# Half of one batch element's values projected in the first attention instead of the second

## The edit

Half 0 of the values (heads 0 to 7) of the first batch element, 13 tiles, becomes a job `v1` of the first attention: from unit 13 of its second batch element on, one tile in every third unit. VectorE copies it to an own tensor, `sh.v[0]`. GpSimd splits what it needs (half of the value weights, the first context) first. The layer between the attentions projects seven tiles of half 1 in place of seven of half 0. In the second attention half 1 has six tiles left, three before the first step and one each in steps 2, 4 and 6.

To make room, the key and query operands of the first attention become four buffers each in place of eight, so a group of the second batch element waits for the same group of the first. One query job moves to unit 2 of the second batch element. The layernorm's result lies in a buffer of exponentials.

```diff
+    VALUES_FROM, VALUES_EVERY = NT, 3
...
     for g in range(G):
-        place(("q", 1, g), 0, 3 * NT - 4 + 3 * g)
+        place(("q", 1, g), 0, 3 * NT - 4 + 3 * g) if g < G - 1 else place(("q", 1, g), 1, 2)
...
+    for t in range(NT):
+        place(("v1", t), 1, VALUES_FROM + VALUES_EVERY * t)
...
-        k_op = [[sb(f"k_op{b}_{g}", [P, SK], F16) for g in range(G)] for b in range(B)]
-        q_op = [[sb(f"q_op{b}_{g}", [P, HG, SQ], F16) for g in range(G)] for b in range(B)]
+        k_op = [sb(f"k_op{g}", [P, SK], F16) for g in range(G)]
+        q_op = [sb(f"q_op{g}", [P, HG, SQ], F16) for g in range(G)]
...
+                if b:
+
+                    sp.wait_ge(s_score, 2 * NT * ((b - 1) * G + g + 1))
...
+                if b:
+
+                    pool.wait_ge(s_score, 2 * NT * ((b - 1) * G + g + 1))
...
-            preparations = [*b2_parts(), mask_1, ones] + [before(i) for i in range(E0)]
-            for b in range(B):
-                for c in range(NC):
-                    preparations += split_ctx(b, c)
+            preparations = split_w1(sh.wv1, wkv1_in[:, INNER:], 0)
+            for c in range(NC):
+                preparations += split_ctx(0, c)
+            preparations += [*b2_parts(), mask_1, ones] + [before(i) for i in range(E0)]
+            for c in range(NC):
+                preparations += split_ctx(1, c)
...
+                elif j[0] == "v1":
+                    s0, r = KT[j[1]]
+                    pe.wait_ge(s_prep, values_ready(j[1] // 4))
+                    for i, (x, y) in enumerate(PASSES):
+                        mm = nc.tensor.matmul(bk_[0:r, :], sh.ctx16[0][x][:, s0:s0 + r], sh.wv1[y][:, 0:BANK],
+                                              start=(i == 0), stop=(i == 2))
...
+                elif j[0] == "v1":
+                    r = KT[j[1]][1]
+                    ins = nc.vector.tensor_copy(sh.v[0][0:r, j[1], :], bk_[0:r, :])
...
-    v_left = [("v", 0, 0, t) for t in range(V_EARLY + 3, NT)]
+    v_left = [("v", 0, 1, t) for t in range(V_EARLY + 3, NT)]
     for n, j in enumerate(v_left):
-        extra[n // 2].append(j)
+        extra[2 + 2 * n].append(j)
     PER = U // 2
-    for n, (b, half) in enumerate(((0, 1), (1, 0), (1, 1))):
+    for n, (b, half) in enumerate(((1, 0), (1, 1)), 1):
         for t in range(NT):
             extra[2 + PER * n + PER * t // NT].append(("v", b, half, t))
```

More of the change, by code:

```diff
@@ L249, in cross_attention_0, with values_ready @@
     CTX_DMAS = 2 if SK % P else 1
+    def values_ready(c):
+        return 2 + 2 * (c + 1)
     with ExitStack() as ctx:
@@ L304, in cross_attention_0 @@
         bank = [ps(f"bank{i}", [P, BANK]) for i in range(2)]
-        ln = Layernorm(nc, ctx, sh, "ln0", split=False, turned=score[SCORES - 1][:, :, :].rearrange("p h q -> p (h q)"))
+        ln = Layernorm(nc, ctx, sh, "ln0", split=False, turned=score[SCORES - 1][:, :, :].rearrange("p h q -> p (h q)"),
+                       xn=e[0][:, 0:TT * P // SQ, :].rearrange("p h (t d) -> p (h t) d", d=P))
         s_x = sem("x_in")
@@ L392, in place_k @@
             def place_k(b, g, s0, r, s, copies=range(CP)):
+                if b:
+                    sp.wait_ge(s_score, 2 * NT * ((b - 1) * G + g + 1))
                 for c in copies:
-                    sp.dma_start(k_op[b][g][W * c:W * c + W, s0:s0 + r],
+                    sp.dma_start(k_op[g][W * c:W * c + W, s0:s0 + r],
                                  k_parts[c % 2][W * g:W * g + W, s0:s0 + r]).then_inc(s, 16)
@@ L472, in place_q @@
                 wait_emptied(pool, job)
+                if b:
+                    pool.wait_ge(s_score, 2 * NT * ((b - 1) * G + g + 1))
                 for i in range(HG):
-                    nc.gpsimd.tensor_scalar(q_op[b][g][:, i, :], q_mix[:, :], head_rows[:, i:i + 1], 1.0,
+                    nc.gpsimd.tensor_scalar(q_op[g][:, i, :], q_mix[:, :], head_rows[:, i:i + 1], 1.0,
                                             ALU.mult, ALU.mult).then_inc(s_qop, 1)
@@ L576, in _ @@
                     preparations.append(scaled(src))
-                for k in range(INNER // BANK):
+                for k in range(pair is sh.wv1, INNER // BANK):
                     preparations += split_w1(pair, src, k)
             assert len(preparations) <= U
+            assert VALUES_FROM > values_ready(NC - 1)
             pool.wait_ge(s_const, 1)
@@ L685, in scores @@
                     o = score[w % SCORES][0:r, :, :]
-                    nc.tensor.matmul(o, k_op[b][g][:, s0:s0 + r], q_op[b][g][:, 2 * half:2 * half + 2, :],
+                    nc.tensor.matmul(o, k_op[g][:, s0:s0 + r], q_op[g][:, 2 * half:2 * half + 2, :],
                                      start=True, stop=False)
@@ L1013, in project @@
                     else:
-                        mm = nc.tensor.matmul(out[:, :], sh.ctx16[0][x][:, n * P:(n + 1) * P], sh.wv1[y][:, 0:BANK],
+                        mm = nc.tensor.matmul(out[:, :], sh.ctx16[0][x][:, n * P:(n + 1) * P], sh.wv1[y][:, BANK:2 * BANK],
                                               start=(i == 0), stop=(i == 2))
@@ L1086, in copy_early @@
                 else:
-                    nc.scalar.activation(sh.v[:, n, 0:BANK], vbank[m % VBANKS][:, :], ACT.Copy).then_inc(s_v, 1)
+                    nc.scalar.activation(sh.v[1][:, n, :], vbank[m % VBANKS][:, :], ACT.Copy).then_inc(s_v, 1)
             def rectify(n):
@@ L1240, in cross_attention_1 @@
     HP = INNER // P
+    H = 2 * HP
     SK = sh.ctx16[0][0].shape[1]
@@ L1283, in cross_attention_1 @@
     steps = [step(s) for s in range(STEPS)]
-    lead_in = [("v", 0, 0, V_EARLY), ("v", 0, 0, V_EARLY + 1), ("q", 0, 0), ("v", 0, 0, V_EARLY + 2)]
+    lead_in = [("v", 0, 1, V_EARLY), ("v", 0, 1, V_EARLY + 1), ("q", 0, 0), ("v", 0, 1, V_EARLY + 2)]
     order = lead_in + [j for todo in steps for j in todo if j[0] in ("t", "v", "k", "q", "pv", "y")]
@@ L1320, in cross_attention_1 @@
         w_gu_in = [x[:, 0:2 * BANK].bitcast(F32).rearrange("d (n f) -> d n f", f=P) for x in sh.ctx_space[0]]
-        CTX_USED = max(jobs.filled(("v", 0, 1, NT - 1)), jobs.filled(("k", 0, HP - 1, NC - 1)))
+        CTX_USED = max(jobs.filled(v_left[-1]), jobs.filled(("k", 0, HP - 1, NC - 1)))
         score = ps("score", [P, NC * BANK])
@@ L1431, in job @@
                     wait_emptied(pe, ("t", d, 1, NC - 1))
-                    wait_emptied(pe, ("v", b, p // (HP // 2), NT - 1))
+                    if b or p >= HP // 2:
+                        wait_emptied(pe, ("v", b, p // (HP // 2), NT - 1))
                     for t in range(NT):
@@ L1436, in job @@
                             h = 2 * p + i
-                            mm = nc.tensor.matmul(bk_[DH * i:DH * (i + 1), 0:P], v[0:r, t, h * DH:(h + 1) * DH],
+                            mm = nc.tensor.matmul(bk_[DH * i:DH * (i + 1), 0:P], v[h // (H // 2)][0:r, t, h % (H // 2) * DH:(h % (H // 2) + 1) * DH],
                                                   eT[d % 2][i][0:r, t, :], start=(t == 0), stop=(t == NT - 1),
@@ L1646, in empty @@
                     r = KT[t][1]
-                    nc.vector.tensor_copy(v[0:r, t, half * BANK:(half + 1) * BANK], bk_[0:r, :]).then_inc(s_emptied["dve"], 1)
+                    nc.vector.tensor_copy(v[half][0:r, t, :], bk_[0:r, :]).then_inc(s_emptied["dve"], 1)
                 else:
@@ L2025, in program @@
         sh.mask_fill = sb("mask_fill", [P, TT])
+        sh.v = [ctx.enter_context(nc.sbuf_tensor("v0", [P, -(-SK // P), INNER // 2], F32, side="right"))]
         with ExitStack() as first:
@@ L2040, in program @@
             sh.before = sb0("before", [P, E0, E0])
-            sh.B2_PREPARED = 5
+            sh.B2_PREPARED = 2 + 2 * len(tiles(SK, BANK)) + 5
             cross_attention_0(nc, sh, a, B, SQ)
             nc.all_engine_barrier()
-            sh.v = ctx.enter_context(nc.sbuf_tensor("v", [P, -(-SK // P), INNER], F32, side="right"))
+            sh.v.append(ctx.enter_context(nc.sbuf_tensor("v1", [P, -(-SK // P), INNER // 2], F32, side="right")))
             sh.k = [[ctx.enter_context(nc.sbuf_tensor(f"k{n}_{i}", [P, SK + SK % 2], F16, side="right")) for i in range(2)]
```

## What the kernel has to compute

```python
x = x + xattn0(layernorm(x), ctx, mask)   # 16 heads of 8; 256 queries, 1601 keys; softmax over the queries
x = x + ffn0(layernorm(x))                # 4 experts
x = x + xattn1(layernorm(x), ctx, mask1)  # 16 heads of 64, the same 1601 keys
x = x + ffn1(layernorm(x))                # 16 experts and a shared one

# xattn1:
k, v = split(ctx @ Wkv)                   # each (batch, 1601, 1024)
out = softmax((x @ Wq) @ k.T * scale + mask1) @ v @ Wout + bout
```

## The kernel as it stood

| what | value |
|---|---|
| time, median of 3 runs | 658.63 us (658.55 to 659.26) |
| profiled execution: its time / its span | 658.92 us / 657.1 us |
| busy: TensorE / VectorE / ScalarE / GpSimd | 605.0 / 454.6 / 457.5 / 292.8 us |
| first attention, about | 0 to 234 us |
| second attention, exponentials of the first and last step | 280.48 and 605.29 us |
| value tiles of the second attention copied by VectorE (L1647) | 45, mean 690 ns |
| slowest / fastest core (spans) | 657.1 / 652.4 us |

### One profiled run, no edit

One profiled execution on the slowest core, in us unless ns is written; L12 is line 12 of the kernel. 1 busy time (PEld: TensorE's weight loads), 2 busy tenths in 40 slices (PEclk: granted clock), 3 DMA queues, 4 the chain that ended last, 5 costly groups with the idle time before them and its releaser, 6 DMA issues. The chain is left out here.

```text
span 657.1 us, 15436 instructions; the slowest of 8 cores (652.4 to 657.1 us)
## 1 busy us (share of the span) xinstructions
PE 605.0 (92%) x5582; PEld 359.3 (55%) x5582; DVE 454.6 (69%) x1084; ACT 457.5 (70%) x1302; POOL 292.8 (45%) x437
## 2 busy tenths in 40 slices
PE   5679999999999969689999999999999999999877
PEld 3334322452222336256777777677777777777635
DVE  3378999889888763576776667675766676676355
ACT  2279999899999955365666767575666676776434
POOL 2102214233545500246465655657667667644224
PEclk9599999999999999989999999999999999999979
DMA  6225830000000000100000001000000000000000
GB/s 110 83 63 125 265 86 18 1 2 2 1 1 1 1 1 1 37 1 1 2 1 1 2 1 34 1 2 1 1 2 1 22 21 1 2 2 1 1 1 17
DMA packets 25729, 15.21 MB, mean 23 GB/s; under 512 B 14387, under 2 KB 23477, under 8 KB 25526
## 3 DMA queue, kind: packets, MB, share of 16 engines
q1 hardware_dynamic: 25654, 14.22, 8.6%
HBM read 10.67 MB, written 0.26 MB: 17 GB/s over the span
## 5 line engine op out<-in xcount | busy, mean ns | idle before, releaser
L791 ACT ACTIVATE a_e<-a_score,a_neg_max 128x256 f32<-128x256 f32 (+1 forms) x416 | 189.8, 617 | 17.6 <-DVE a_neg_max L886 17.5
L1677 DVE TENSOR_SCALAR_CACHE_REDUCE a_e<-a_score,mask_fill 128x577 f32<-128x577 f32 (+1 forms) x128 | 131.7, 1048 | 46.6 <-PE a_score L1460 46.6
L886 DVE TENSOR_REDUCE a_neg_max<-a_score 128x2 f32<-128x512 f32 (+1 forms) x208 | 136.9, 683 | 35.4 <-PE a_score L688 34.2
L1621 POOL TENSOR_SCALAR a_e<-a_e,a_recip 128x1601 f32<-128x1601 f32 x64 | 102.0, 1604 | 125.2 <-DVE a_recip L1689 125.2
L791 ACT ACTIVATION_READ_ACCUMULATOR a_e<-a_score,a_neg_max 128x1 f32 (+1 forms) x416 | 132.0, 351 | 0.0
L1524 ACT ACTIVATE a_eT<-a_bank 128x512 f32<-128x512 f32 (+1 forms) x160 | 77.6, 534 | 43.9 <-PE a_bank L1425 43.8
L1531 ACT ACTIVATE a_e<-a_e,a_least 128x1601 f32<-128x1601 f32 x64 | 103.6, 1622 | 1.6 <-DVE a_least L1684 1.6
L1425 PE MATMUL a_bank<-ident,a_e 128*128 128x128 f32 (+1 forms) x832 | 99.4, 276 | 2.8 <-POOL a_e L1621 2.8
L1437 PE MATMUL a_bank<-a_eT,v 128*64 128x128 f32 (+1 forms) x1664 | 98.0, 275 | 0.7 <-DVE a_eT L1653 0.7
L1437 PEld LDWEIGHTS a_bank<-a_eT,v 128*64 128x64 f32 (+1 forms) x1664 | 90.2, 137 | 13.8 <-issue 12.7
L1425 PEld LDWEIGHTS a_bank<-ident,a_e 128*128 128x128 f32 (+1 forms) x832 | 89.6, 140 | 7.1 <-issue 3.1
(11 more groups left out here) (219 smaller groups left out, 662.7 us busy)
## 6 DMA issues: line engine op xcount, KB each, us to landing
a_k_op<-a_k_parts SPq DMA_DIRECT2D x28, 100.1 KB, 2.2
a_mask_i<-in_mask_BxSxS_ik SPq DMA_DIRECT2D x2, 1089.0 KB, 9.3
a_mask_i<-in_mask_BxSxS_ik SPq DMA_DIRECT2D x2, 512.0 KB, 7.6
a_ctx_rows<-in_ctx SPq DMA_DIRECT2D x2, 512.0 KB
a_wkv_in<-in_L_xattn_Wkv SPq DMA_DIRECT2D x1, 1024.0 KB
a_ctx_rows<-in_ctx SPq DMA_DIRECT2D x2, 256.0 KB, 3.1
a_wq_in<-in_L_xattn_Wq SPq DMA_DIRECT2D x1, 512.0 KB
a_w_e_in<-in_L_ffn_ew SPq DMA_DIRECT2D x1, 512.0 KB
```

The lines of the kernel that those rows point to most:

```text
L791: ex = nc.scalar.activation(e[n % SLOTS][0:r, i, :], score[w % SCORES][0:r, i % 2, :], ACT.Exp, bias=neg_max[n % SLOTS][0:r, i:i + 1], acc ...
L886: nc.vector.tensor_reduce(neg_max[n % SLOTS][0:r, w % 2 * 2:w % 2 * 2 + 2], score[w % SCORES][0:r, :, :], AX.X, ALU.max, negate=True).then ...
L1621: nc.gpsimd.tensor_scalar(x, x, recip[u % SLOTS][:, 0:1], 1.0, ALU.mult, ALU.mult).then_inc(s_norm, 1)
L1677: nc.vector.tensor_scalar(e[u % SLOTS][:, w], taken(i, half), sh.mask_fill[:, b * QT + q:b * QT + q + 1], None, ALU.add, ALU.min, accum_ou ...
```

## Timing with the edit

The kernel now needs 1.4% less time.

The median time fell from 658.59 to 649.91 us; the ratio is 0.9862 with a 95% interval of 0.9844 to 0.988. One of the four executions after was a slow one, 709.89 us with cores 4 to 7 at a granted clock of 0.86 to 0.90; it is in the median and not in the ratio. The profiled execution took 650.21 us, with a span of 648.4 us on its slowest core (core 2; before it was core 7 with 657.1 us).

What follows compares the result with a forecast made beforehand. TensorE was taken to bound the second attention and ScalarE the first. 658.6 − 8.5 (13 tiles removed) + 0.8 (cost in the first attention) = 651 us; predicted 651.0 us, range 649.0 to 655.0.

Steps and rivals of the forecast that it cites:

- The price of a tile, 0.65 us: Second attention, where TensorE sets the pace: each of 13 value tiles taken out saves 0.65 us, 8.5 us in all.
- The three tiles of the first two steps: Second attention's first two steps, where TensorE also idles: three removed tiles may give only part of their 2 us.
- The first attention takes the tiles in: First attention, where ScalarE sets the pace: added tiles absorbed but for about 0.8 us, moved query job included.
- the new waits on the shared buffers: First attention's rings: their waits are met long before they matter; no separate cost given.
- The forecast's load on VectorE: First attention, late second batch element: tile copies lift VectorE by 1.9 us in 15, from 12.50 to about 14.4 busy.
- The way to the other side: First attention: every added tile's matmuls and copy lie in ScalarE's loop, adding 17.4 us, ending at 667.5; slower given 0.07.
- The sum: Whole kernel: 658.6 us less 8.5 from the second attention plus 0.8 in the first gives 651 us.

## Looking back

### Why the prediction was right

**The price of a tile, 0.65 us: right.** The forecast was that each of the 13 value tiles taken out of TensorE's list in the second attention shortens it by 0.65 us, 8.5 us in all. The price was read from the distance of like steps (9.75 us with one tile and 9.10 with none, 11.29 with two and 9.98 with none), not from the matmul records. The steps with the change bear it out: ten tiles fewer between the exponentials of steps 1 and 10 made that stretch about 6.5 us shorter on every core (95.20 to 88.71 us on the slowest). With the tiles put back and all else of the change kept, the stretch was 95.21 us and the kernel took 658.86 us, beside 658.67 us of before. That is the main cause: TensorE's list in the second attention is without gaps, and it became shorter. The Trainium skill, on its page TensorE: Matmul & The Clock Gate, section "Wait — 56ns, not 53.3ns?", gives 215.7 ns from start to start of matmuls of 512 columns at the full clock; three are 0.65 us by that, an estimate, and the trace agrees: six matmuls less made a step 1.31 us shorter.

**The three tiles of the first two steps: right to set them apart.** The forecast was that they might give only part of 2 us, though its sum counted them in full. The two of step 0 gave 1.30 us, on every core. Their matmuls stood between the first scores and the keys, and the first exponential waits for the keys' chain: GpSimd splits the four keys one by one, ScalarE copies the next query only behind the last of them, and VectorE takes the second half of the scores only behind that query. The start of step 0, before:

```profile
270.41 1.47 PE L1460 MATMUL a_score<-k,a_qT 64*128 64x512 f16 x12 [0.38 <-DVE a_qT L1639]
271.81 1.47 PE L1418 MATMUL a_bank<-wv,ctx 128*128 128x512 f16 x6
273.12 1.46 PE L1411 MATMUL a_bank<-ctx,wk 128*128 128x512 f16 x6
...
278.42 0.23 ACT L1515 ACTIVATE a_k_in<-a_bank 128x65 f32<-128x65 f32 x1 [1.22 <-POOL k L1580]
...
279.04 0.42 DVE L1639 SCALAR_TENSOR_TENSOR a_qT<-a_bank,a_qT 128x256 f16<-128x256 f32 x1 [3.42 <-ACT a_qT L1506]
...
280.48 1.63 ACT L1531 ACTIVATE a_e<-a_e,a_least 128x1601 f32<-128x1601 f32 x1 [1.56 <-DVE a_least L1684]
```

and after:

```profile
271.10 1.47 PE L1488 MATMUL a_score<-k,a_qT 64*128 64x512 f16 x12 [0.37 <-DVE a_qT L1667]
272.50 2.21 PE L1438 MATMUL a_bank<-ctx,wk 128*128 128x512 f16 x12
...
279.88 1.63 ACT L1559 ACTIVATE a_e<-a_e,a_least 128x1601 f32<-128x1601 f32 x1 [1.56 <-DVE a_least L1712]
```

The keys start 1.40 us after the first scores' start in place of 2.71, and the exponential 8.78 us after it in place of 10.07. The tile of step 1 gave nothing (11.38 and 11.37 us between the exponentials of steps 0 and 1). There the trace has the exponential behind ScalarE's copies of the transposed weights, which wait for GpSimd's normalising and for reciprocals 5.95 us after the step's first exponential in both kernels; no tile is in that chain. No run took that tile alone away.

**The first attention takes the tiles in: right, and more fully than forecast.** The forecast was 0.8 us of cost, the moved query job included, and that the new waits on the shared buffers would be met early; there was no cost. From first to last reciprocal it took 196.2 us in the mean of the cores (before 196.3), and with the 13 tiles left out altogether the kernel took 650.12 us, as with them (649.91). From 165 to 225 us ScalarE started an exponential every 0.45 us in all three. The forecast's load on VectorE was too high: 14.4 of 15 us busy was expected, and it was 12.49. Eleven copies of 0.68 us went into 60 us, yet its busy time rose by 1.25 us only (49.11 to 50.36). In part that is the records: two maxima that follow each other at once take 1.26 to 1.29 us in the records, and 1.39 to 1.40 where they wait for their scores. Busy time of records that overlap, or that hold waiting, cannot be summed. The margin is finite all the same, and it was not VectorE's, the only one that the forecast weighed: with each of the 13 tiles computed twice there the kernel took 654.86 us, 4.95 us more. TensorE then had 5.91 us of work in three units (a unit is one tile of keys for one group of heads), without a gap, where ScalarE's exponentials need 5.43; with one tile, 5.26. So ScalarE kept the pace by only 0.17 us in three units, which the forecast had not worked out.

**The way to the other side did not come about.** It had matmuls and copy of every tile in ScalarE's loop, 17.4 us. The tiles as moved cost nothing, and when each was computed twice, the second set cost 0.38 us a tile and not 1.34.

**The sum: right, with two small errors that cancel, which is luck.** 8.5 us less 0.8 us was forecast, 7.7 us. The second attention gave 6.48 + 1.30 = 7.8 us, since the tile of step 1 gave nothing, and the cost was nothing as well. The measured 8.7 us (7.9 to 10.3 by the interval) is about 1 us more, which is not shown to be the tiles'. On the slowest cores the stretch from the last step's exponential to the end took 1.60 us less (51.81 to 50.21), with TensorE's granted clock at 0.89 in it before and 0.96 after, and the way to the first scores took 0.70 us more, at 0.73 in place of 1.00. In the mean of the cores these two are -0.66 and +0.50 us. With the tiles put back the way to the first scores was as long as after (6.19 us in the mean of the cores, 6.21 after, 5.71 before), so it does not go with the tiles. Whether the change has a part in the clock of the last stretch was not tried.

### What to carry to other kernels

Price a piece of work by the distance between equal instructions of steps that hold two, one or none of it; that distance has all overlap in it, and a record does not. Here work moved for nothing from a stage that one engine fills into a stage that another engine paces, because the pacing engine's instructions kept their distance; watch that distance, not the busy shares. Work out the slack of every engine that the moved work uses, from distances between its starts: VectorE looked nearly full here, and TensorE was the one that ran out when the tiles were doubled. One tile in three units was free, and a second cost more than half of what it costs in the full stage.

### What the runs showed of the hardware

The granted clock of TensorE differed between cores and kernels in the last layer, where the same work runs. By stretch, about 10 to 22 us after the layer's first matmul, core 7 before:

```profile
631.00:635.00 4.00, 2.55 (x8) 0.85 (x9) 3.73 (x13) 1.23 (x2) 1.15 (x1) 0.64 0.00 0
635.00:639.00 4.00, 3.68 (x21) 2.05 (x19) 0.59 (x3) 0.60 (x1) 0.00 (x0) 0.50 0.00 0
639.00:643.00 4.00, 3.74 (x32) 2.17 (x31) 3.12 (x6) 2.24 (x4) 1.46 (x2) 1.00 0.00 0
```

and core 2 after:

```profile
624.00:628.00 4.00, 1.80 (x8) 0.74 (x9) 3.76 (x12) 1.36 (x3) 1.15 (x1) 1.00 0.00 0
628.00:632.00 4.00, 3.39 (x29) 1.92 (x27) 2.37 (x6) 1.23 (x2) 0.00 (x0) 1.00 0.00 0
632.00:636.00 4.00, 4.00 (x37) 2.47 (x36) 2.57 (x4) 2.39 (x4) 2.81 (x3) 1.00 0.00 0
```

The third number from the end is the clock: 0.50, the level of 1.2 GHz, through the second stretch and part of the first in the one, and 1.00, 2.4 GHz, throughout in the other. In both TensorE had just sat idle for 2.34 us until VectorE was done (up to 631.35 and 624.57 us), after the same matmuls. From the last step's exponential to the end the cores took 49.4 to 52.3 us before, with three of eight above 51 us, and 49.4 to 52.0 us after, with one. With the tiles put back it was three of eight again, on core 7 with the same dip:

```profile
634.00:638.00 4.00, 3.92 (x19) 2.19 (x19) 0.72 (x4) 0.60 (x1) 0.00 (x0) 0.50 0.00 0
```

With the tiles left out or computed twice no core was above 51 us. One execution of each kernel was traced, so this may be chance; the cores above 51 us before lie 1.2 to 2.9 us behind the other five in that stretch, in a time that the slowest core sets, and that comes on top of what a change does itself.

The same shows ahead of the second attention's first scores. Where the granted clock was 1.00 from the second attention's first matmul to those scores, this took 5.51 us, and where it was 0.73 to 0.77 in the mean, partly at the lower level, it took 6.2 to 6.5 us, on every core of all five kernels. Just before it TensorE had sat idle for 2.81 us in both, on core 7 before and core 2 after. At 1.00 were six of eight cores before, one after, one with the tiles put back, three with them left out and four with them computed twice.
